# A fifth probability slot, an earlier and reordered head, and the second global front turned on TensorE

### What does this kernel compute?

```python
def sdpa(q, k, v, mask):
    scores = einsum('bhqd,bhkd->bhqk', q, k) / sqrt(HD)
    probs = softmax(where(mask, scores, -1e30), axis=-1)
    return einsum('bhqk,bhkd->bhqd', probs, v)

def global_latent_attn(x, wq, w_kv_down, w_k_up, w_v_up, wo):
    q = split_heads(x @ wq, H)
    latent = x @ w_kv_down
    k, v = split_heads(latent @ w_k_up, KVH), split_heads(latent @ w_v_up, KVH)
    q, k = qk_norm(rope(q, BASE_G)), qk_norm(rope(k, BASE_G))
    k, v = repeat_kv(k), repeat_kv(v)
    return merge_heads(sdpa(q, k, v, causal)) @ wo

def attn(x):        # local_gqa_attn: the same with its own wk, wv and (diff >= 0) & (diff < 32)
    x = x + global_latent_attn(rmsnorm(x, norm1_w), ...)
    return x + local_gqa_attn(rmsnorm(x, norm2_w), ...)

def ffn(x):
    h = layernorm(x) * ln_gamma + ln_beta
    shared_out = silu(h @ ternary(shared_w1).T) @ ternary(shared_w2).T
    top_prob, top_idx = top1(softmax(h @ router_w.T))
    return shared_out + top_prob * expert[top_idx](h)   # silu(h @ w1.T) @ w2.T, ternary

x = x + layernorm(attn(layernorm(x)))
x = x + layernorm(ffn(layernorm(x)))
```

### What was edited?

The head is reordered: the loads that the global weights need go first on ScalarE's queue, the others to the queue of SyncE with semaphores of their own, the steps `casts` and `latent` are taken out of `weights`, the statistics no longer stand behind the weights, and a first exponential runs on ScalarE ahead of its work. `(G, 1)` joins `TURNED`, so that the root of the second global front is worked out on VectorE and its queries and keys are turned on TensorE. The probabilities get a fifth slot, for which `hp`, `h1p`, `s1s` and `fo` move into memory that the raw and ternary weights had held. The split of the queries makes its two halves at their own size and then copies each of them out twice. With the new durations, knobs and pulls (all 14 rows of `PULL` change) the lists of all engines are drawn anew.

```diff
-KNOBS = {"half1": 1215, "half0": 7208, "whole": 0.37, "look": 0.04, "merge": -1e+09, "stay": -1334}
+KNOBS = {"half1": -330, "half0": 7255, "whole": 0.48, "look": 0, "merge": -0.16, "stay": 69}
...
-TURNED = ((G, 0), (L, NB - 1))
-NP = 4
+TURNED = ((G, 0), (G, 1), (L, NB - 1))
+NP = 5
...
-LANDED = 20.2
+LANDED_G, LANDED_L, LANDED = 6.5, 13.5, 21.5
...
-        op((PE, "weights"), 2.0, earliest=7.45)
-        op((DVE, "weights"), 2.1, earliest=7.45)
-        op((POOL, "weights"), 3.7)
-        op((ACT_E, "weights"), 13.2)
+        op((DVE, "casts"), 0.5, earliest=4.6)
+        op((PE, "latent"), 0.45, earliest=LANDED_G)
+        op((DVE, "latent"), 0.3, (PE, "latent"))
+        op((PE, "weights"), 0.9, (DVE, "latent"))
+        op((DVE, "weights"), 0.75, (PE, "weights"), (DVE, "casts"))
+        op((POOL, "weights"), 4.5)
+        op((ACT_E, "weights"), 5.3)
...
-        op((DVE, "stat", a, b), (0.69, 0.4), (DVE, "weights") if g else (DVE, "wo", G, b), *old(DVE, "norm", a, p),
-           earliest=(9.5 if b else 7.0) if g else 0)
+        op((DVE, "stat", a, b), (0.69, 0.4), *old(DVE, "norm", a, p), *([] if g else [(DVE, "wo", G, b)]),
+           earliest=(4.3, 9.0, 10.5, 11.5, 15.0, 15.5, 16.0, 16.5)[min(b, 7)] if g else 0)
...
-        hp = sb("hp", [P, 2, QB], F16)
+        hp = early[:, NE * QB + 2 * NE * P:NE * QB + 2 * NE * P + QB].bitcast(F16).rearrange("p (k q) -> p k q", k=2)
...
-            sp.dma_start(ident[:], ident_d).then_inc(small_in, 16)
-            sp.dma_start(rope[:], rope_d).then_inc(small_in, 16)
-            sp.dma_start(wraw[G][:, 0:P], g_wq).then_inc(wa_in, 16)
-            sp.dma_start(kvd[:], g_kv_down).then_inc(wa_in, 16)
-            sp.dma_start(kvup[:, 0:32], g_k_up).then_inc(wa_in, 16)
-            sp.dma_start(kvup[:, 32:64], g_v_up).then_inc(wa_in, 16)
-            sp.dma_start(nw[G][:], col(norm1_w)).then_inc(wa_in, 16)
-            sp.dma_start(rw[:], router_w).then_inc(wa_in, 16)
-            for b in range(1, NB):
+            sp.dma_start(ident[:], ident_d).then_inc(ident_in, 16)
+            sp.dma_start(rope[:], rope_d).then_inc(rope_in, 16)
+            sp.dma_start(X[:, tiles(1), :], x_v[:, tiles(1), :]).then_inc(x_in[1], 16)
+            sp.dma_start(wraw[L][:, 0:P], l_wq).then_inc(wl_in, 16)
+            sp.dma_start(wraw[L][:, P:QKW], l_wk).then_inc(wl_in, 16)
+            sp.dma_start(wraw[L][:, QKW:PW], l_wv).then_inc(wl_in, 16)
+            sp.dma_start(nw[L][:], col(norm2_w)).then_inc(wl_in, 16)
+            for b in range(2, 4):
                 sp.dma_start(X[:, tiles(b), :], x_v[:, tiles(b), :]).then_inc(x_in[b], 16)
+            sp.dma_start(wo_sb[G][:], g_wo).then_inc(wl_in, 16)
+            sp.dma_start(wo_sb[L][:], l_wo).then_inc(wl_in, 16)
+            sp.dma_start(band[:], band_d).then_inc(wl_in, 16)
+            sp.dma_start(rank[:], rank_d).then_inc(wl_in, 16)
+            sp.dma_start(gb[:, 0:1], col(ln_gamma)).then_inc(wl_in, 16)
+            sp.dma_start(gb[:, 1:2], col(ln_beta)).then_inc(wl_in, 16)
+            for b in range(4, NB):
+                sp.dma_start(X[:, tiles(b), :], x_v[:, tiles(b), :]).then_inc(x_in[b], 16)
+            sp.dma_start(w1n[:, 0:NE * FT, :], ew1.rearrange("e (t p) d -> p (e t) d", p=P)).then_inc(wf_in, 16)
+            sp.dma_start(w1n[:, NE * FT:, :], sw1.rearrange("(t p) d -> p t d", p=P)).then_inc(wf_in, 16)
+            sp.dma_start(w2n[:, 0:NE, :], ew2.rearrange("e p f -> p e f")).then_inc(wf_in, 16)
+            sp.dma_start(w2n[:, NE, :], sw2).then_inc(wf_in, 16)
...
-                act.dma_start(wraw[L][:, 0:P], l_wq).then_inc(wf_in, 16)
-                act.dma_start(wraw[L][:, P:QKW], l_wk).then_inc(wf_in, 16)
-                act.dma_start(wraw[L][:, QKW:PW], l_wv).then_inc(wf_in, 16)
-                act.dma_start(nw[L][:], col(norm2_w)).then_inc(wf_in, 16)
-                act.dma_start(wo_sb[G][:], g_wo).then_inc(wf_in, 16)
-                act.dma_start(wo_sb[L][:], l_wo).then_inc(wf_in, 16)
-                act.dma_start(band[:], band_d).then_inc(wf_in, 16)
-                act.dma_start(rank[:], rank_d).then_inc(wf_in, 16)
-                act.dma_start(gb[:, 0:1], col(ln_gamma)).then_inc(wf_in, 16)
-                act.dma_start(gb[:, 1:2], col(ln_beta)).then_inc(wf_in, 16)
-                act.dma_start(w1n[:, 0:NE * FT, :], ew1.rearrange("e (t p) d -> p (e t) d", p=P)).then_inc(wf_in, 16)
-                act.dma_start(w1n[:, NE * FT:, :], sw1.rearrange("(t p) d -> p t d", p=P)).then_inc(wf_in, 16)
-                act.dma_start(w2n[:, 0:NE, :], ew2.rearrange("e p f -> p e f")).then_inc(wf_in, 16)
-                act.dma_start(w2n[:, NE, :], sw2).then_inc(wf_in, 16)
+                act.dma_start(kvd[:], g_kv_down).then_inc(wa_in, 16)
+                act.dma_start(kvup[:, 0:32], g_k_up).then_inc(wa_in, 16)
+                act.dma_start(kvup[:, 32:64], g_v_up).then_inc(wa_in, 16)
+                act.dma_start(wraw[G][:, 0:P], g_wq).then_inc(wa_in, 16)
+                act.dma_start(nw[G][:], col(norm1_w)).then_inc(wa_in, 16)
+                act.dma_start(rw[:], router_w).then_inc(wa_in, 16)
+                act.wait_ge(const_ready, 1)
+                act.activation(first_exp[:], mhalf[:, 0:1], ACT.Exp)
...
-                        pe.wait_ge(wf_in, 16 * 14)
+                        pe.wait_ge(wl_in, 16 * 10)
...
+            def casts():
+                dve.wait_ge(ident_in, 16)
+                dve.tensor_copy(identb[:], ident[:]).then_inc(prep_read, 1)
+                dve.tensor_copy(identh[:], ident[:]).then_inc(prep_read, 1)
+
+            def latent():
+                s = ("weights",)
+                wait_full(dve, s, 0)
+                dve.tensor_copy(kvdT[:], bank(s, 0)[0:32, 0:P]).then_inc(free(s, 0), 1)
+
             def weights():
                 s = ("weights",)
-                dve.wait_ge(small_in, 32)
                 dve.wait_ge(wa_in, 16 * 6)
-                dve.tensor_copy(identb[:], ident[:]).then_inc(prep_read, 1)
-                dve.tensor_copy(identh[:], ident[:]).then_inc(prep_read, 1)
-                wait_full(dve, s, 0)
-                dve.tensor_copy(kvdT[:], bank(s, 0)[0:32, 0:P]).then_inc(free(s, 0), 1)
-
                 dve.tensor_scalar(wqkv[G][:, 0:P], wraw[G][:, 0:P], nw[G][:, 0:1], None, ALU.mult)
...
-                for i in range(n):
-                    ins = dve.tensor_copy(qe[a][:, i, :, 0:2, :], whole[:, i].unsqueeze(2).broadcast_to([P, H, 2, HD]))
-                link(ins)
-                for i in range(n):
-                    ins = dve.tensor_tensor(qe[a][:, i, :, 2:4, :], whole[:, i].unsqueeze(2).broadcast_to([P, H, 2, HD]),
-                                            qe[a][:, i, :, 0:2, :], ALU.subtract)
+                hi, lo = [qd[a][:, k, 0:n] for k in range(2)]
+                link(dve.tensor_copy(hi, qn[a][:, 0:n, 0:P]))
+                link(dve.tensor_tensor(lo, qn[a][:, 0:n, 0:P], hi, ALU.subtract))
+                for k, half in enumerate((hi, lo)):
+                    ins = dve.tensor_copy(qe[a][:, 0:n, :, 2 * k:2 * k + 2, :].rearrange("p i h t d -> p (i h) t d"),
+                                          half.rearrange("p i (h d) -> p (i h) d", d=HD).unsqueeze(2).broadcast_to([P, n * H, 2, HD]))
```

More of the change, by code:

```diff
@@ new lines @@
+    "unitg": (4784.8, -11101.1, 5242.2, 3682.6, 5400, -9503.9, -10977.5, -10771.1),
+    "unitl": (5242, 1330.2, 2826, 1800.6, -9354.6, 3347.8, 4665, 965.4),
+    "weights": (-13901.2, -12761.2, 3676.6, -9922.3, -15218.9, -10316.5, -13631.5, 1693.3),
+    "frontg": (-9653.3, -9699.7, -13724.2, -11737.5, -15402.7, -12686.3, -9905.1, 3519.2),
+    "frontl": (-9458.4, -12916.6, 1862.8, -15084.2, 2633.7, -11535.7, 3303.6, 3693.1),
+    "pvg": (4744.8, 965.4, -9763.6, -17044.1, -13644.5, -11176.2, -17705.1, -15083.1),
@@ new lines @@
+    "pvl": (-15472.5, -14432.8, 3192.1, -13132.1, 2161.8, -8593.5, -18090.6, -10236.7),
+    "oevacg": (-14816.5, -9720.7, 3581.9, 3047.3, 4805.7, -12083.1, -9328.1, -15440.5),
+    "oevacl": (-12565.9, -9445, -10173.4, -10236.7, 2385.7, -12861.4, -15943.6, 5242),
+    "closeg": (-11879.3, -13939.6, -9137.1, 5237.3, -13318.1, -10947.3, -172.1, -115.5),
+    "closel": (-12845.8, -14943.1, -11266.5, 3704, -12354.6, 5242.2, 2859.9, 4237),
+    "norms": (3450.6, -9558.8, -13419, -19178, -9401.1, -10221.4, -13293.8, 4760.6),
@@ L56 @@
+    "feed1": (-341.5, -8593, -9941.2, -1727.3, -12132.9, -15482.5, -13967.8, -13065.1),
+    "feed2": (1137, -12120, -11892.5, -13624, -13320, -15085.2, -14056.5, -9846.3),
 }
@@ L154, in weights @@
         op = self.op
-        op((PE, "weights"), 2.0, earliest=7.45)
-        op((DVE, "weights"), 2.1, earliest=7.45)
-        op((POOL, "weights"), 3.7)
-        op((ACT_E, "weights"), 13.2)
+        op((DVE, "casts"), 0.5, earliest=4.6)
[5 more added lines that the diff above has]
+        op((ACT_E, "weights"), 5.3)
         for k, t in enumerate((0.35, *[0.95] * 6, 1.8)):
```

(49 more changed lines are left out.)

### What did one profiled run look like?

The page is one execution under the profiler, slowest core; times in us unless marked ns, Lnnn a source line. Parts: engine busy times, 40 slices in busy tenths (PEclk is TensorE's granted clock), DMA queues, the critical chain, the costliest instruction groups (busy, mean ns, idle before and its releaser), DMA issues.

```text
span 469.3 us, 15823 instructions
## 1 busy us (share of the span) xinstructions
PE 419.9 (89%) x6319; PEld 231.9 (49%) x6319; DVE 337.2 (72%) x964; ACT 346.5 (74%) x478; POOL 190.1 (41%) x454
## 2 busy tenths in 40 slices
PE   0356998889999999999999999999999999999998
PEld 0233444534455454455445555454454554755675
DVE  1699999974675868476584866676886787886465
ACT  0153789779999999988999998899787887326012
POOL 3279878664672457553152631221241021021101
PEclk9999799989999999999999999999999999999999
DMA  7604206340022003222020020000020000000000
GB/s 199 176 1 47 47 2 98 46 90 11 2 46 48 1 15 48 48 48 46 3 47 14 3 47 3 7 8 1 10 36 17 15 1 8 8 1 14 2 1 11
DMA packets 43272, 14.98 MB, mean 32 GB/s; under 512 B 36280, under 2 KB 42432, under 8 KB 43200
## 3 DMA queue, kind: packets, MB, share of 16 engines
q1 hardware_dynamic: 39776, 11.05, 13.4%
q10 hardware_dynamic: 3424, 2.92, 2.2%
HBM read 4.39 MB, written 1.05 MB: 12 GB/s over the span
## 4 chain that ended last, share of the span: by engine, by line
PE 54%; ACT 13%; DVE 12%; issue 10%; POOL 6%; DMA 3%; SPq 2%; ACTq 0%; DVEq 0%; POOLq 0%
PE psum L1246 18%; ACT prob L1039 12%; PE psum L1217 9%; PE psum L1226 6%; PE psum L1353 5%; PE psum L1342 5%; PE psum L1211 2%; PE psum L1153 1%; PE psum L1277 1%; PE psum L1312 1%; DMA qT<-qe_g 1%; DMA qT<-qe_l 1%; DMA rw<-in_L_ffn_router_w_dram 1%; PE psum L1259 1%; PE psum L1267 1%
## 5 line engine op out<-in xcount | busy, mean ns | idle before, releaser
L1039 ACT ACTIVATE prob<-psum 128x1024 f32<-128x1024 f32 (+3 forms) x352 | 303.1, 943 | 49.9 <-PE psum L1217 48.4
L1246 PE MATMUL psum<-prob,V 128*32 128x256 f32 (+3 forms) x3040 | 171.2, 352 | 5.9 <-POOL prob L955 4.2
L1246 PEld LDWEIGHTS psum<-prob,V 128*32 128x32 f32 x3040 | 78.4, 111 | 62.8 <-issue 25.3
L1217 PE MATMUL psum<-qT,kT 32*128 32x256 f16 (+3 forms) x1520 | 82.4, 256 | 15.0 <-ACT prob L1039 11.2
L1217 PEld LDWEIGHTS psum<-qT,kT 32*128 32x128 f16 x1520 | 29.2, 92 | 74.4 <-ACT prob L1039 42.8
L955 POOL TENSOR_SCALAR_AFFINE_SELECT prob<-prob 128x512 f32<-128x512 f32 x64 | 43.1, 690 | 26.9 <-ACT prob L1039 26.2
L973 POOL TENSOR_SCALAR frs<-fmv 128x1 f32<-128x1 f32 x16 | 3.4, 215 | 89.4 <-DVE fmv L1747 89.4
L1226 PE MATMUL psum<-band,identb 128*128 128x320 bf16 x243 | 36.0, 299 | 0.0
L1353 PE MATMUL psum<-t2T,h1p 128*128 128x512 f16 x128 | 30.3, 380 | 1.1 <-ACT prob L1039 0.8
L1342 PE MATMUL psum<-early,t1T 128*128 128x256 f16 x256 | 30.0, 273 | 0.0
L1226 PEld LDWEIGHTS psum<-band,identb 128*128 128x128 bf16 x243 | 23.3, 98 | 9.0 <-issue 0.6
(11 more groups left out here) (239 smaller groups left out, 635.8 us busy)
## 6 DMA issues: line engine op xcount, KB each, us to landing
X<-in_L_attn_hidden_dram SPq DMA_DIRECT2D x8, 128.0 KB, 6.9
early<-in_L_ffn_expert_w_dram ACTq DMA_DIRECT2D x1, 1024.0 KB, 7.0
out_dram<-X SPq DMA_DIRECT2D x16, 64.0 KB, 1.5
band<-in_band_dram ACTq DMA_DIRECT2D x1, 320.0 KB, 3.8
rope<-in_rope_dram SPq DMA_DIRECT2D x1, 256.0 KB, 3.6
early<-in_L_ffn_shared_w_dram ACTq DMA_DIRECT2D x2, 128.0 KB, 9.7
qT<-qe_l SPq DMA_TRANSPOSE x14, 3.0
kT<-ke_g SPq DMA_TRANSPOSE x7, 4.0
```

The source lines that it names most:

```text
L1039: act.activation(d, src, ACT.Exp, scale=float(HD) ** -0.5 * QSCALE ** -2).then_inc(exp_done, 1)
L1217: ins = pe.matmul(psum[:, at[m] + c:at[m] + c + w], kT[a][rows, t % kept[a], g, :], query_rows(a, b, g, rows, q, w), start=(a == G and k = ...
L1246: ins = pe.matmul(o[32 * m:32 * m + 32, at + q:at + q + w], V[a][:, t % kept[a], V_AT[g]:V_AT[g] + 32], prob[:, n % NP, m, c:c + w], start ...
```

### How fast was the old version?

| | |
|---|---|
| median of 3 runs | 471.88 us (470.68 to 472.49) |
| profiled execution | 471.06 us |
| its span | 469.3 us, 15823 instructions |
| TensorE (PE) busy | 419.9 us (89%) |
| its weight loads (PEld) | 231.9 us (49%) |
| ScalarE (ACT) busy | 346.5 us (74%) |
| VectorE (DVE) busy | 337.2 us (72%) |
| GpSimd (POOL) busy | 190.1 us (41%) |
| granted clock of TensorE | 0.989 of full speed |

### Did it help?

New time over old: 1.0083, so slower.

The kernel after takes 475.29 us (median of 6 runs, 473.86 to 476.10) beside 471.59 us for the kernel before on the same chips (470.13 to 472.49). The ratio is 1.0083, 95% interval 1.0062 to 1.0104: slower by 0.8%. The profiled execution spans 474.0 us instead of 469.3 us.

The account below looks back on a forecast made before the run. TensorE was taken to bound the kernel, the time falling with its idle time. 8 us from the head and 1 us from fifth slot and lists gave 471.9 - 9 = 463 us, range 456.5 to 469.0.

Parts of the forecast that it names:

- What bounds the kernel: Whole span: TensorE bounds it, 20.3 us idle after 50 us and 28.8 before; time falls by the idle time the head loses.
- The reordered head: Before 50 us: first projection at 9.5 us, first scores at 20 to 22 us, 8 to 9 us sooner; 8 us taken.
- The second front: Second global front, without transpose by DMA and GpSimd's root: scores some 12 us earlier; 13 us at most, about 5 if VectorE limits.
- The fifth slot and the new lists: After 50 us, on TensorE's 20.3 us of idle time: 1 us more gain, uncertain in sign since the whole order changes.
- The way in which the time could end on the other side: After 50 us: wrong queue order, VectorE late for attention, TensorE idle 20 to 32 us, 475 us; slower overall 0.07.

### Why was the prediction wrong?

Forecast were 463.0 us with a range of 456.5 to 469.0 us and a chance of 0.07 for slower; measured were 475.29 us against 471.59 us, slower by 0.8%. The main cause is the new lists: with the head, the second front and the five slots of the change and only the order of the steps and their banks taken from the kernel before, the kernel took 467.31 us, 8.0 us less than the changed kernel, and 6.7 us of the difference are idle time of TensorE between 100 and 440 us (21.5 against 14.8 us). Part by part, the kernel before (471.25 us) went to 464.05 us with the head and the slots alone, to 467.31 us with the second front turned as well, and to 475.29 us with the new lists.

**What bounds the kernel: right.** The prediction held that TensorE bounds it and that the time follows TensorE's idle time. Span and idle time did move together: 5.7 us less idle up to 50 us, 8.9 us more after it, 1.8 us more busy, and a span longer by 4.7 us (the sum is 5.0 us, as the stretches before were cut at 469.0 us).

**The reordered head: right in its worth, half right in its times.** It was taken to bring 8 us. With loads, first steps and query split of the change, the lists before and the second front left on GpSimd and DMA, the kernel took 464.05 us against 471.25 us: 7.2 us. The first projection was forecast for 9.5 us and came at 9.67 us. The first scores were forecast for 20 to 22 us and came at 23.47 us, 6.1 us sooner and not 8 to 9: from first projection to first scores it had been 13.67 us before (15.92 to 29.59) and was 13.80 us after, and the forecast shortened that stretch with no row that said so.

**The second front: wrong.** Its scores were to start some 12 us earlier; the gain was put at 13 us at most and at about 5 if VectorE limits, and the sum (8 from the head and 1 from slot and lists) took none of it. They started at 35.11 us instead of 43.47 us, but the head alone brought that to 36.25 us, so the new path was worth about 1 us at that point. It cost VectorE more than the 2.3 us forecast (the first root, from 21.25 to 23.75 us, had in fact taken 2.5 us): the root ran from 24.29 to 29.56 us, 5.3 us, since GpSimd's masks ran beside it and a step of 0.20 us took 0.67 us. VectorE had no time to spare: from 20 to 50 us it was busy 28.3 of 30 us before and 28.8 us after. Under the lists before, the turned front cost 3.3 us (467.31 against 464.05 us), 2.1 us where both ran at the same mean clock of 0.989. The forecast named VectorE as the limit and then took from it only that the gain would be smaller, not that it would turn round.

**The fifth slot and the new lists: this is the step that failed.** The prediction said "1 us more, uncertain in sign". The slot alone moved nothing: 464.05 us with five, 464.32 us with four under one order, which was drawn for four; six slots under the new lists took 474.44 us against 475.29 us. The lists cost 8.0 us where the sum had a gain of 1 us. They also cost time when the second front was put back: 476.19 us under the new lists, with 7.4 us more idle time of TensorE between 100 and 440 us than the same kernel under the lists before (464.05 us). The way in which the time could end on the other side was described closely, a new order that lets TensorE's idle time after 50 us rise from 20 to 32 us and ends at 475 us (measured: 29.2 us, 475.3 us), but everything that ends slower was priced at 0.07. That its number fits is in part luck: it took 9 us of gain in the head and 12 us of new idle time, where 5.7 and 8.9 us were measured, and it blamed a late VectorE, whose new waits after 50 us come to 3.2 us, while the waits for ScalarE's exponentials grew by 4.3 us. The diff held evidence for more: it replaced all 14 rows of the priorities and all knobs, so that nothing held in place an order with 20.3 us of idle time in 419 us. The scheduler's own length, the end of the last step by its assumed durations, was at hand for both kernels; the third line puts the lists before under the durations, the turned front and the slots of the changed kernel:

```
lists before: 464.47 us
lists after:  464.50 us
lists before, turned front, durations after: 464.03 us
```

By its own reckoning, then, the change gained nothing, which was a reason to doubt a forecast of 9 us. But the plan does not hold the loss either: under the same assumed durations the two orders differ by 0.5 us, and on the chip by 8.0 us. The lists before ended 3.3 us over that plan (467.3 us), the new ones 10.8 us (475.3 us). So nearly all of the loss comes from where the chip departs from what the scheduler assumes, and the new order bears that worse. Which assumptions are off was not tried.

**What the new lists do differently.** They share out the two kinds of work otherwise: from 100 to 200 us VectorE is busy 72.9 us (64.9 before) and ScalarE 87.6 us (95.2 before), from 300 to 400 us it is the reverse, VectorE 63.7 us (75.9) and ScalarE 87.9 us (83.4). The stretches, first after and then before (stretch, its length, TensorE, its weight loads, VectorE, ScalarE, GpSimd, clock, DMA):

```profile
100.00:200.00 100.00, 93.21 (x1566) 50.79 (x1570) 72.92 (x204) 87.62 (x119) 59.66 (x146) 1.00 0.17 31
300.00:400.00 100.00, 94.66 (x1456) 48.05 (x1453) 63.70 (x170) 87.87 (x110) 22.20 (x51) 1.00 0.05 10
...
100.00:200.00 100.00, 94.82 (x1614) 48.39 (x1618) 64.90 (x188) 95.16 (x124) 53.85 (x139) 0.98 0.19 35
300.00:400.00 100.00, 96.77 (x1417) 51.76 (x1413) 75.93 (x212) 83.41 (x109) 21.56 (x53) 1.00 0.07 12
```

Exponentials are thus done later and feed-forward work earlier, and TensorE's waits for exponentials after 50 us grow from 12.3 to 16.6 us (13.0 us with the whole change under the lists before). That this shift, and not the fine order within it, makes the idle time is argued from these rows and was not tried by itself; nor was it tried which of the 14 rows or knobs does it, or how much is the order of the steps and how much their banks.

### What carries over to other kernels?

When a change redraws the order of every engine, price the new order as a term of its own: divide the idle time of the engine that bounds the kernel by stretches, and ask what keeps it low where it is low already. To find out what a structural change is worth, freeze the order as data and change one thing under it; a worth so found holds for that order (the second front cost 3.3 us under one, and under the other no cost stood out from the spread). A schedule's own length says what its assumed durations say: here two orders 0.5 us apart in the plan were 8.0 us apart on the chip. Work moved to an engine that is busy 94% of a stretch, as VectorE was here, has to be paid for there, whatever wait it removes elsewhere. And before a difference of one or two microseconds is put down to a change, compare runs with the same granted clock.

### What did the runs show of the hardware?

Small VectorE steps with two inputs in SBUF stretch while GpSimd masks run: in the root of the second front, with the whole change under the lists before, `nt_g` of 128x40 took 0.20 us at 25.47 us, between two masks, and 0.67 us at 28.12 us, beside one, an addition of about 0.47 us to a step of 40 elements. The GPSIMD Engine Reference of the Trainium skill (Specifications) says that GpSimd shares its SBUF interfaces with VectorE and contends with VectorE instructions that have two SBUF inputs; the trace agrees, at 0.67 against 0.20 us. In the same root a step with one input stretched too: the first one into `ny_g` took 0.55 us at 24.19 us, beside a mask that began at 24.05 us, and 0.18 us in the changed kernel at 24.51 us, ahead of its masks.

The granted clock from 20 to 50 us, a mean over time at 2.4 and at 1.2 GHz, was 0.98 before and 0.89 with the head alone. With the turned front it was 0.79 to 0.83 in three profiled runs and 0.89 in the fourth, the one with six slots, whose lists are those of the changed kernel. The new lists with the front put back had 1.00. TensorE had been busy 4.2 of the first 20 us before and 5.7 to 5.8 us in all the others, so that figure does not tell the clock that follows.

The mean clock of a whole run varied too: 0.978 to 0.993 in the six runs of the changed kernel, 0.978 to 0.989 in the eight with its turned front under the lists before. In those eight the time went with it, 466.1 to 466.5 us at 0.989 and 468.2 to 468.9 us at 0.978. So of the 3.3 us that the turned front costs, about 1.1 go with the clock and 2.1 remain at the same clock.
